# Rounding the high halves of the gated product on VectorE instead of ScalarE

## The diff under test

VectorE copies h_a into ha_hi, where ScalarE did so. The order on VectorE also changes: in the body, the last low half (block 3) comes ahead of the attention residual, and no longer behind it. The other two bodies and the work ahead of the loop are changed alike.

```diff
 # ScalarE
-            def silu_rounded(tile, m):
-                wait(act, silu_done, count(tile, K, m + 1))
-                wait(act, h1_ps, count(before(tile), K))
-                nc.scalar.activation(ha_hi[:, m, :], h_a[m % 2][:], ACT.Copy).then_inc(ha_hi_done, 1)
...
                 tanh_half(ahead1, 1)
                 if finish:
                     ffn_normed(behind)
-                silu_rounded(ahead1, 0)
                 gelu(tile, 0, 2)
-                silu_rounded(ahead1, 1)
                 tanh_half(ahead1, 2)
                 r_copied(ahead2)
-                silu_rounded(ahead1, 2)
                 gelu(tile, 1, 2)
                 tanh_half(ahead1, 3)
                 gelu(tile, 2, 2)
-                silu_rounded(ahead1, 3)
                 gelu(tile, 3, 2)
...
 # VectorE
+            def silu_rounded(tile, m):
+                wait(dve, silu_done, count(tile, K, m + 1))
+                wait(dve, h1_ps, count(before(tile), K))
+                nc.vector.tensor_copy(ha_hi[:, m, :], h_a[m % 2][:]).then_inc(ha_hi_done, 1)
...
                 silu_times(ahead1, 0)
                 scores_masked(ahead2)
                 silu_gate(ahead1, 1)
+                silu_rounded(ahead1, 0)
                 silu_times(ahead1, 1)
                 ha_low(ahead1, 0)
+                silu_rounded(ahead1, 1)
                 ha_low(ahead1, 1)
                 silu_gate(ahead1, 2)
                 silu_times(ahead1, 2)
+                silu_rounded(ahead1, 2)
                 ha_low(ahead1, 2)
                 attn_stats(ahead2)
                 silu_gate(ahead1, 3)
                 silu_times(ahead1, 3)
+                silu_rounded(ahead1, 3)
+                ha_low(ahead1, 3)
                 residual1(ahead2)
-                ha_low(ahead1, 3)
```

More of the change, by code:

```diff
@@ L515, in _ @@
             tanh_half(t0, 1)
-            silu_rounded(t0, 0)
             tanh_half(t0, 2)
-            silu_rounded(t0, 1)
             tanh_half(t0, 3)
-            silu_rounded(t0, 2)
-            silu_rounded(t0, 3)
             steps(body, without_attention, last_body, act.Fori)
@@ L748, in _ @@
             silu_times(t0, 1)
+            silu_rounded(t0, 0)
             ha_low(t0, 0)
@@ L751, in _ @@
             silu_times(t0, 2)
+            silu_rounded(t0, 1)
             ha_low(t0, 1)
@@ L754, in _ @@
             silu_times(t0, 3)
+            silu_rounded(t0, 2)
             ha_low(t0, 2)
             residual1(t1)
+            silu_rounded(t0, 3)
             ha_low(t0, 3)
```

## The computation

```python
x = x + _layernorm(_L0_attn_ref(_layernorm(x), ...))
x = x + _layernorm(_L0_ffn_ref(_layernorm(x), ...))

def _L0_ffn_ref(x, ...):
    h = silu(_tlin(x, w1_w, w1_s)) * _tlin(x, w2_w, w2_s)   # the gated product
    h = gelu(_tlin(h, h1_w, h1_s), approximate=False)
    h = gelu(_tlin(h, h2_w, h2_s), approximate=False)
    return _tlin(h, w3_w, w3_s)
```

## Baseline

| what | value |
|---|---|
| time, median of 3 runs | 503.25 us (502.07 to 506.42) |
| the profiled execution: its time | 502.17 us |
| the profiled execution: its span | 500.1 us |
| TensorE matmul busy | 454.4 us (91%) |
| VectorE busy | 386.5 us (77%) |
| ScalarE busy | 311.3 us (62%) |
| GpSimd busy | 218.0 us (44%) |
| mean granted TensorE clock | 0.975 |

### Profiler output for the unedited kernel

One profiled execution on the slowest core, in us unless ns is written; L12 is line 12 of the kernel. 1 busy time (PEld: TensorE's weight loads), 2 busy tenths in 40 slices (PEclk: granted clock), 3 DMA queues, 4 the chain that ended last, 5 costly groups with the idle time before them and its releaser, 6 DMA issues.

```text
span 500.1 us, 7918 instructions
## 1 busy us (share of the span) xinstructions
PE 454.4 (91%) x2286; PEld 366.7 (73%) x2286; DVE 386.5 (77%) x1122; ACT 311.3 (62%) x536; POOL 218.0 (44%) x188
## 2 busy tenths in 40 slices
PE   6837899999999999999999999999999999999873
PEld 5734687877778787877778687877778687877651
DVE  5438689797878789797878889788878889787423
ACT  4404566767667566767667576767657576767751
POOL 2310426264444536254444526354454626344442
PEclk9868899999999999999999999999999999999998
DMA  8010000200102010200202010100202020100001
GB/s 302 5 45 1 21 2 1 64 1 5 60 1 64 0 63 0 63 0 0 63 0 63 0 63 0 56 7 0 63 0 63 0 63 0 42 0 31 13 0 63
DMA packets 20241, 16.09 MB, mean 32 GB/s; under 512 B 1024, under 2 KB 17664, under 8 KB 19968
## 3 DMA queue, kind: packets, MB, share of 16 engines
q1 hardware_dynamic: 19936, 15.67, 9.7%
q10 hardware_dynamic: 288, 0.21, 0.2%
HBM read 7.48 MB, written 4.19 MB: 23 GB/s over the span
## 4 chain that ended last, share of the span: by engine, by line
PE 40%; issue 22%; DVE 20%; POOL 11%; ACT 5%; DMA 1%; POOLq 1%; DVEq 0%; ACTq 0%
PE ps_h L848 17%; PE ps_z L848 9%; POOL rstd L288 8%; DVE xs L559 7%; DVE stats L531 3%; PE ps_att L805 2%; PE ps_z L790 2%; ACT ha_hi L406 2%; PE ps_att L797 2%; POOL hc_lo L294 2%; DVE ha_lo L546 2%; PE ps_z L779 2%; DVE gate L614 2%; DVE h_a L620 2%; PE ps_att L816 1%
## 5 line engine op out<-in xcount | busy, mean ns | idle before, releaser
L418 ACT ACTIVATE h_g<-ps_h,scales 128x512 f32<-128x512 f32 x128 | 88.0, 688 | 73.7 <-PE ps_h L848 73.5
L288 POOL TENSOR_TENSOR rstd<-var_eps,neg_half 128x4 f32<-128x4 f32 x64 | 70.2, 1097 | 101.2 <-DVE var_eps L543 99.7
L848 PE MATMUL ps_h<-hb_hi,w_hi 128*128 128x512 f32 x256 | 102.6, 401 | 5.0 <-ACT hc_hi L420 5.0
L848 PE MATMUL ps_h<-ha_lo,w_hi 128*128 128x512 f32 x256 | 103.8, 405 | 1.7 <-DVE ha_lo L546 1.7
L848 PE MATMUL ps_h<-ha_hi,w_hi 128*128 128x512 f32 x256 | 103.2, 403 | 0.0
L848 PE MATMUL ps_h<-hb_lo,w_hi 128*128 128x512 f32 x256 | 100.0, 391 | 0.0
L294 POOL TENSOR_TENSOR hc_lo<-h_g,hc_hi 128x512 fp32r<-128x512 f32 x48 | 61.7, 1287 | 81.9 <-ACT hc_hi L420 81.9
L546 DVE TENSOR_TENSOR ha_lo<-h_a,ha_hi 128x512 fp32r<-128x512 f32 x64 | 62.6, 978 | 18.0 <-ACT ha_hi L406 18.0
L294 POOL TENSOR_TENSOR hb_lo<-h_g,hb_hi 128x512 fp32r<-128x512 f32 x48 | 61.7, 1297 | 11.3 <-ACT hb_hi L420 11.3
L848 PEld LDWEIGHTS ps_h<-ha_lo,w_hi 128*128 128x128 f32 x256 | 48.9, 191 | 17.9 <-DVE ha_lo L546 8.6
L848 PEld LDWEIGHTS ps_h<-hb_hi,w_hi 128*128 128x128 f32 x256 | 48.2, 188 | 14.9 <-ACT hc_hi L420 5.8
(11 more groups left out here) (103 smaller groups left out, 737.2 us busy)
## 6 DMA issues: line engine op xcount, KB each, us to landing
x_in<-in_x SPq DMA_DIRECT2D x16, 256.0 KB, 3.1
x_late<-x SPq DMA_DIRECT2D x16, 256.0 KB, 2.6
out<-result SPq DMA_DIRECT2D x15, 256.0 KB, 2.3
w_raw<-in_ffn_w SPq DMA_DIRECT2D x2, 1024.0 KB, 8.7
w_raw<-in_ffn_w SPq DMA_DIRECT2D x1, 512.0 KB, 5.7
w_raw<-in_ffn_w SPq DMA_DIRECT2D x1, 256.0 KB, 9.9
out<-result SPq DMA_DIRECT2D x2, 128.0 KB, 1.9
table<-in_table ACTq DMA_DIRECT2D x1, 193.5 KB, 2.9
```

The source lines that it names most:

```text
L288: nc.gpsimd.tensor_tensor(rstd[:, i, :], var_eps[:, i, :], neg_half[:], ALU.pow).then_inc(ln_rstd[i], 1)
L418: nc.scalar.activation(h_g[m][:], ps_h[m % 2][:], ACT.Gelu, scale=s_m).then_inc(done, 1)
L848: return nc.tensor.matmul(out, w, half if exact else half.bitcast(F32), start=start, stop=stop)
```

## On the chip

The kernel now needs 7.2% more time.

The changed kernel takes 539.5 us (median, 536.95 to 542.02), against 503.14 us for the kernel before: a ratio of 1.0723 with a 95% interval of 1.0681 to 1.0764, about 36 us slower.

The account below looks back on a forecast made before the run. VectorE's run was taken to set the tile period; copies less vanished ScalarE waits, with GpSimd collisions set against other gains, came to +0.6 us per tile, about +9 us on 503.14 us: 512 us, range 499 to 526.

Parts of the forecast that it names:

- VectorE's run sets the period: Steady tile of about 28.3 us: VectorE's run ending in xs sets its length; shortening it gives back 10 us at most.
- An undisturbed copy on VectorE costs between half of 0.685 us and all of it: Four one-input copies added to VectorE in each tile: 1.4 to 2.7 us per tile.
- The copies less VectorE's vanished waits for ScalarE: VectorE, copies minus 1.2 us of waits per tile: net +0.2 to +1.5 us, over 14 tiles +3 to +21 us.
- Collisions with GpSimd: First copy falls inside GpSimd's result, losing up to 1 us per tile; earlier last ha_lo and GELUs count against this.
- The rivals: Experiments' theories: GpSimd's simultaneous SBUF work makes most of the loss, or four more VectorE operations do; no chances given.
- TensorE's wait for xs: TensorE's one large gap, 10.3 us over 13 tiles, about 0.8 us each; a longer VectorE run widens it.
- The strongest way to a faster kernel: Half-price copies miss GpSimd's work, handoffs vanish, TensorE's xs wait closes: 494 us; faster by over 1% had chance 0.17.

## Afterwards

### Why the prediction was wrong

The prediction was 512 us, range 499 to 526; the kernel took 539.5 us. The direction was right, the size was not.

**VectorE's run sets the period: right.** In the changed kernel VectorE works 27.61 us of the 30.99 us that a tile of 512 tokens takes, before 23.95 of 28.29, with the granted clock at 1.00 in both. The changed kernel and four variants of it each ended within 5 us of what VectorE's own extra time per tile, read from their traces, adds up to.

**An undisturbed copy on VectorE costs between half of 0.685 us and all of it: right.** It took 0.42 us when GpSimd's work was cut. The Trainium skill, page "VectorE: DVE Perf Modes", section "Mode 2×_2P — use both read ports for one tensor", says that an operation with one source and with source and destination in SBUF can get two elements per cycle even in fp32. The trace fits that: 0.42 us for the copy against 0.69 us for a two-input subtraction of the same shape, though not half.

**The copies less VectorE's vanished waits for ScalarE come to +0.2 to +1.5 us per tile: right as far as it goes.** Four undisturbed copies are 1.70 us per tile and the wait saved is 1.10 us, so +0.6 us. Over 15 tiles that is the whole 9 us that the prediction added.

**Collisions with GpSimd cost up to 1 us per tile, and other gains offset that, so that the net stays at +0.6 us: this step failed.** Only the first of the four copies was counted, and its cost was taken back for the new place of the last ha_lo (the subtraction that makes the low half of the product) and for earlier work on ScalarE. The bound held for that one copy, which took 1.22 to 1.36 us in the steady tiles in place of 0.42. But the fourth copy also starts inside a GpSimd operation there, and ends 0.28 us after it, at 1.22 us. Two of the four ha_lo start inside a GpSimd operation as well (1.50 and 1.66 us in the tile shown, in place of 0.69). The last ha_lo did gain in its new place (1.06 or 1.26 us before, 0.69 after), but the four together lost. Over the run copies lose 4 x (0.803 - 0.424) = 1.52 us per tile, and ha_lo 4 x (1.116 - 0.997) = 0.48 us more than before: 2.0 us, about 30 us over 15 tiles, where the estimate left nothing beyond the undisturbed cost. This is the main cause of the 36 us. With GpSimd's work in that stretch cut to a few columns in both kernels, the same change cost about 1 us (493.52 against 492.49 us), within the spread of the runs.

The rivals were tested. With only the second and third of the four copies moved, which averaged 0.675 us and removed nearly all of VectorE's waits for ScalarE, the kernel took 506.19 us; with only the first and fourth moved, at 1.186 us a copy, 531.98 us. So the number of copies does not explain the loss. With the copy replaced by the product run a second time, one large input in PSUM, that operation took 0.740 to 0.744 us every time, also where it began inside a GpSimd operation, and the kernel 529.37 us. That operation did not collide, but it is longer than an undisturbed copy, so most of the loss stayed.

The Trainium skill, page "SBUF — State Buffer", section "Who interferes with whom", calls the ports that VectorE shares with GpSimd an exclusive lock: a VectorE copy in the two-port mode waits for the whole GpSimd instruction that came first, and an operation with at most one SBUF input outside that mode does not wait. Both agree with the trace for GpSimd's 128x512 operations: a copy of 1.23 us ending just behind one, and the product at 0.742 us unmoved. That the whole instruction holds VectorE does not fit GpSimd's inverse root of 128x4, over which VectorE's one-input scalings of x kept their length (the last section has the rows); there the measurement decides.

**TensorE's wait for xs (the normalised input that it transposes) widens: wrong place, same account.** It stayed at 11.5 us (11.6 before). TensorE stops earlier in the tile, for the last high half of the product (15.6 us, new) and for VectorE's low half of the second hidden layer, hc_lo (18.2 us, before 0.2). By the time of xs, the whole pipeline has already shifted.

**The strongest way to a faster kernel, 494 us by copies that miss GpSimd's work: only half right.** With GpSimd's work cut, the copies were undisturbed and the changed kernel took 493.52 us, but the kernel before gained by the same cut and took 492.49 us. The faster time comes from the cut, not from the move.

### What to carry to other kernels

Before moving an elementwise operation to VectorE, lay GpSimd's timeline over the place where it will stand: where GpSimd began first, a copy cost the rest of that operation and 0.28 us here, not its undisturbed 0.42 us, and what follows can slide into the next one. A mean longer than another operation of the same form (ha_lo 0.997 us against 0.685 for hc_lo in the kernel before) is a sign that the engine collides already; with GpSimd's work cut, that mean fell to 0.690 us. Then add up the time per tile of the engine that sets the period, operations at their stretched length less waits that vanish; here that sum, from the durations in each kernel's own trace, gave five outcomes to within 5 us.

### What the runs showed of the hardware

A copy that began inside one of GpSimd's 128x512 operations ended 0.28 to 0.29 us after it, less than the copy's whole undisturbed length of 0.42 us; an ha_lo, with two inputs in SBUF, ended 0.55 us after it. GpSimd is held up as well: its hc_lo, usually 1.28 us, reached 1.75 us in the changed kernel. And not every GpSimd operation holds VectorE: in the kernel before, the four scalings of x, one large input in SBUF, took 1.11 us in all while GpSimd's inverse root of 128x4 ran from 251.18 to 252.21 us over most of them, and the same 1.11 us in the first tile, where GpSimd was idle. The two timelines (VectorE, then GpSimd):

```profile
251.00 1.11 DVE L603 TENSOR_SCALAR x<-x,mean_var,rstd 128x128 f32<-128x128 f32 x4
252.25 3.05 DVE L559 TENSOR_SCALAR xs<-x_in,mean_var,rstd 128x127 f32<-128x127 f32 x4
```

```profile
251.18 1.03 POOL L288 TENSOR_TENSOR rstd<-var_eps,neg_half 128x4 f32<-128x4 f32 x1 [0.85 <-DVE var_eps L543]
252.18 2.52 POOL L294 TENSOR_TENSOR hb_lo<-h_g,hb_hi 128x512 fp32r<-128x512 f32 x2
```

The four scalings of xs, nearly the same shape, took 3.05 us: the first two began inside GpSimd's hb_lo of 512 columns and took 1.31 us each, the other two 0.33 us each.
